# Other start addresses for the tiles of a fused attention and FFN kernel

### Which function is being tuned?

```python
def _L0_cond_ref(x, conditions, weights):
    return jnp.einsum('bct,bcd->bdt', x, weights[conditions])

def _L0_attn_ref(x, W_qkv, W_out):          # 4 x 512 rows, 256 channels
    q, k, v = jnp.split(x @ W_qkv.T, 3, axis=-1)
    ...
    q, k = phi(q), phi(k)
    out = q * jnp.cumsum(k * v, axis=2) / (q * jnp.cumsum(k, axis=2) + EPS)
    ...
    return out @ W_out.T * HD ** (-0.5)

def _L0_cond2_ref(x, W, A, Bm, scalings, adapter_idx):
    H = jnp.einsum('btd,od->bto', x, W)
    xa = jnp.einsum('btd,brd->btr', x, A[adapter_idx])
    delta = jnp.einsum('btr,bor->bto', xa, Bm[adapter_idx]) * scalings[adapter_idx][:, None, None]
    return H + delta

def _L0_ffn_ref(x, w_gate, w_up, w_down):
    h = silu(x @ w_gate) * (x @ w_up)
    return _sparsify_2to4(h) @ w_down

x = x + _L0_attn_ref(_L0_cond_ref(x, ...), ...)
x = x + _L0_ffn_ref(_L0_cond2_ref(x, ...), ...)
```

### Which lines change?

The small index and scalar tiles, which lay behind the large ones or between them, are allocated first, followed by a tile `shelf` of 64 floats per partition that nothing uses. `lscale`, `lid` and `eps` become columns of one tile `scalars`. `first_cond`, which is used only at the start, becomes a view of `silu`. No instruction is added or taken away, and all keep their order and shapes.

```diff
+        cidx = sb("cidx", [P, 1], I32)
+        aidx = sb("aidx", [P, B], I32)
+        scalars = sb("scalars", [P, 3])
+        lscale, lid, eps = (scalars[:, n:n + 1] for n in range(3))
+        fidx = sb("fidx", [P, GRP + 1], I32)
+        frow = sb("frow", [P, GRP], I32)
+        sb("shelf", [P, 64])
         qkv_hi, qkv_lo = (sb(f"qkv_{s}", [P, KH, 3 * T], F32R) for s in ("hi", "lo"))
         wo_hi, wo_lo = (sb(f"wo_{s}", [P, KH, T], F32R) for s in ("hi", "lo"))
...
         kcs = sb("kcs", [P, KH, NT])
         guess = expo
-        eps = sb("eps", [P, 1])
         x1 = sb("x1", [P, KH, NT])
...
         silu = sb("silu", [P, 2, NT])
+        first_cond = silu[:, 0, 0:GRP * C].rearrange("p (g d) -> p g d", g=GRP)
         beats = sb("beats", [P, 2, 2, NT], BF16)
...
         idle = sb("idle", [P, NT], BF16)
-        cidx = sb("cidx", [P, 1], I32)
-        aidx = sb("aidx", [P, B], I32)
-        lscale = sb("lscale", [P, 1])
-        lid = sb("lid", [P, 1])
         lmask = sb("lmask", [P, B])
...
-        first_cond = sb("first_cond", [P, GRP, C])
-        fidx = sb("fidx", [P, GRP + 1], I32)
-        frow = sb("frow", [P, GRP], I32)
```

### Where does the old version spend its time?

How to read it: one execution, slowest core, us unless ns; L and a number is a source line. 1 busy time by engine, 2 the same in 40 slices (tenths; PEclk the granted TensorE clock), 3 DMA queues, 4 the chain that set the end, 5 groups by cost and what they waited for, 6 DMA issues and landing times.

```text
span 454.7 us, 6095 instructions
## 1 busy us (share of the span) xinstructions
PE 441.4 (97%) x1961; PEld 348.9 (77%) x1963; DVE 414.2 (91%) x614; ACT 255.0 (56%) x382; POOL 6.6 (1%) x13
## 2 busy tenths in 40 slices
PE   6997999999999999999999999999999999999996
PEld 2745877788788787887878887887878887888875
DVE  2598699999999999999999899999999999998986
ACT  2456796546834746548645648349465468245331
POOL 5000000000000000000000000000000000000000
PEclk9898999999999999999999999999999999999999
DMA  5861100000310004000130004000130002000101
GB/s 142 292 225 46 53 2 0 1 0 1 96 48 1 0 0 144 0 0 0 49 95 0 0 0 144 0 0 0 45 99 0 0 0 92 0 1 0 46 2 46
DMA packets 16076, 19.02 MB, mean 42 GB/s; under 512 B 5265, under 2 KB 10961, under 8 KB 16065
## 3 DMA queue, kind: packets, MB, share of 16 engines
q1 hardware_dynamic: 15088, 17.44, 11.6%
q10 hardware_dynamic: 704, 0.85, 0.7%
q0 software_dynamic: 272, 0.59, 0.4%
HBM read 14.23 MB, written 4.65 MB: 42 GB/s over the span
## 4 chain that ended last, share of the span: by engine, by line
PE 88%; DVE 8%; issue 1%; DMA 1%; POOL 1%; ACT 1%; DVEq 0%
PE front_ps L319 10%; PE front_ps L320 9%; PE front_ps L321 9%; PE gate_ps L319 7%; PE gate_ps L321 7%; PE gate_ps L320 7%; PE up_ps L320 6%; PE up_ps L321 6%; PE up_ps L319 6%; PE down_ps L319 6%; PE down_ps L321 6%; PE down_ps L320 6%; PE front_ps L342 4%; POOL first_cond L299 1%; DVE hid L937 1%
## 5 line engine op out<-in xcount | busy, mean ns | idle before, releaser
L621 ACT ACTIVATE silu<-gate_ps 128x512 f32<-128x512 f32 x64 | 38.1, 596 | 28.3 <-PE gate_ps L321 27.4
L319 PE MATMUL gate_ps<-h_lo,gate_hi 128*128 128x512 f32 x128 | 51.9, 405 | 0.0
L321 PE MATMUL gate_ps<-h_hi,gate_hi 128*128 128x512 f32 x128 | 50.6, 395 | 0.0
L319 PE MATMUL up_ps<-h_lo,up_hi 128*128 128x512 f32 x128 | 50.6, 395 | 0.0
L321 PE MATMUL up_ps<-h_hi,up_hi 128*128 128x512 f32 x128 | 50.6, 395 | 0.0
L320 PE MATMUL up_ps<-h_hi,up_lo 128*128 128x512 f32 x128 | 50.6, 395 | 0.0
L320 PE MATMUL gate_ps<-h_hi,gate_lo 128*128 128x512 f32 x128 | 50.4, 394 | 0.0
L886 DVE TENSOR_TENSOR hid<-silu,up_ps 128x512 f32<-128x512 f32 x64 | 43.5, 680 | 6.9 <-PE up_ps L321 4.3
L319 PE MATMUL down_ps<-sparse_lo,wd_hi 128*128 128x512 f32 (+1 forms) x128 | 49.3, 385 | 0.0
L634 ACT CAST sparse_hi<-hid 128x1024 fp32r<-128x1024 f32 (+1 forms) x34 | 33.3, 1000 | 28.4 <-DVE hid L937 28.2
L321 PE MATMUL down_ps<-sparse_hi,wd_hi 128*128 128x512 f32 (+1 forms) x128 | 49.0, 383 | 0.0
(11 more groups left out here) (162 smaller groups left out, 937.7 us busy)
## 6 DMA issues: line engine op xcount, KB each, us to landing
xrow<-in_x_rows SPq DMA_DIRECT2D x8, 512.0 KB
xcol<-in_x_cols SPq DMA_DIRECT2D x8, 512.0 KB, 3.7
out_y<-y SPq DMA_DIRECT2D x7, 512.0 KB, 2.8
hid<-in_w_gate SPq DMA_DIRECT2D x1, 1024.0 KB, 4.9
hid<-in_w_up SPq DMA_DIRECT2D x1, 1024.0 KB, 7.1
mag<-in_w_qkv ACTq DMA_DIRECT2D x1, 768.0 KB, 5.0
mag<-in_w_down SPq DMA_DIRECT2D x1, 512.0 KB, 7.8
y<-in_w_down SPq DMA_DIRECT2D x1, 512.0 KB, 10.0
```

Source lines behind the costliest of these rows:

```text
L319: nc.tensor.matmul(ps, w_hi, v_lo, start=start and n == 0, stop=False)
L321: last = nc.tensor.matmul(ps, w_hi, v_hi, start=False, stop=stop and n == len(terms) - 1)
L621: nc.scalar.activation(silu[:, b % 2], gate_ps[b % 2][:], ACT.Silu).then_inc(silu_made, 1)
```

### How fast was the old version?

| what | before |
|---|---|
| time, median of 3 (lowest to highest) | 454.79 us (454.15 to 455.66) |
| span of the profiled execution | 454.7 us |
| TensorE matmul busy, instructions | 441.4 us (97%), 1961 |
| TensorE weight load busy | 348.9 us (77%) |
| VectorE busy | 414.2 us (91%) |
| ScalarE busy | 255.0 us (56%) |
| GpSimd busy | 6.6 us (1%) |
| chain that ended last, by engine | PE 88%, DVE 8%, issue 1%, DMA 1%, POOL 1%, ACT 1% |
| DMA | 19.02 MB, mean 42 GB/s |

### Faster or slower?

The kernel now needs 0.9% less time.

| what | before | after |
|---|---|---|
| time, median (lowest to highest) | 455.23 us (454.15 to 456.03) | 450.75 us (450.06 to 451.21) |
| ratio to before, 95% interval | | 0.991 (0.9885 to 0.9935) |
| span of the profiled execution | 454.7 us | 449.4 us |
| TensorE matmul busy, instructions | 441.4 us, 1961 | 437.0 us, 1961 |
| VectorE busy | 414.2 us | 413.5 us |

What follows compares the result with a forecast made beforehand. TensorE, busy the whole 51.00 us of a loop step, was taken as the bound; 960 matmuls times 6.7 ns save 6.4 us, all on the path, giving 448.6 us, 8 times in 10 between 446.0 and 451.3 us.

Steps and rivals of the forecast that it cites:

- the share of the gain that the other engines would let through: Whole kernel: all 6.4 us lies on TensorE's path; some tenths may return as waits for silu, hid and sparse.
- The cause: Tiles allocated behind `eps`: its 4 bytes move x1, xa and h2 off the common residue, costing 6.7 ns a matmul.
- The rate: Gate and up matmuls start 233 ns apart against 227 ns for down matmuls; the address causes the 6.7 ns.
- Multiples of 1024: xc and sparse: an extra gain if 1024 bytes suit them better is possible, but no row shows it; no size given.
- Weights: Gate, up and down weights lie on the common residue; only 960 matmuls with moving operands behind `eps` were priced.
- The sum, the step that was off: Gate, up, adapter and LoRA matmuls: 120 times 8 tiles is 960, times 6.7 ns is 6.4 us, all on the path.
- VectorE's room: Loop step: VectorE busy 48.74 of 51.00 us, about 2.3 us of room, into which the 0.8 us gain fits.
- The rival: VectorE's bf16 selection tiles or x1: instructions over 5% slower, VectorE becomes the limit, about 457 us; chance of slower 0.03.

### Why was the prediction right, and where it was not?

The prediction was 448.6 us, 446.0 to 451.3, and the time is 450.75 us. The direction and the mechanism were right; one term, the share of the gain that the other engines would let through, was mis-sized.

- **The cause.** The prediction held that the 4 bytes of `eps` had pushed x1, xa and h2 off the start address that the other tiles read by matmuls shared, and that matmuls reading them paid for it. That is the main cause of the measured outcome and was shown: with nothing but `eps` allocated last, in the old layout, x1, xa and h2 start 32 bytes lower, the matmuls that read them follow each other every 227 ns instead of 233, and the kernel took 0.9914 of its time (with the whole change 0.991). A step of the loop was then within 0.04 us of the step with the whole change.
- **The rate.** It computed 6.7 ns a matmul, from 233 ns for gate and up against 227 ns for the down product. After the change the gate and up matmuls follow each other every 227 ns. In the profile that is seen in the distance of the starts, and in the mean duration of 395 ns that became 389 to 390 ns, not in a busy share, which is 97% in both.
- **Multiples of 1024.** It said that no row shows a further gain from them, and none was seen in the rate: starts 128 bytes past such a multiple gave the same 227 ns. By the medians the kernel with only `eps` moved won 3.5 us and the whole change 4.5 us; the intervals of the ratios, 0.9895 to 0.9933 and 0.9885 to 0.9935, don't tell them apart.
- **Weights.** It priced moving operands only. That was no error for this change, since all weights share the common start in both kernels, but it is not the whole: with the weight tiles alone 32 bytes off, every float32r matmul of 512 columns needed 233 ns, the down product too, and the kernel took 457.3 us. Whether each start counts by itself or the difference between the two operands' starts is open, as no run had both off alike.
- **The sum, the step that was off.** 960 matmuls times 6.7 ns gave 6.4 us, all of it was taken to lie on the path, "the per-step gain of 0.8 us fits into VectorE's room", and only some tenths were to return as waits. A step became 0.45 us shorter, not 0.80, and the kernel 4.5 us shorter. VectorE's room, 51.00 less 48.74 us, was a total over the step and said nothing of the place where TensorE needs a result. From the last matmul of the second projection (q0) to the first of the sixth of eight gate and up blocks (block 5) the step takes 22.70 us before and 22.68 us after: a chain of ScalarE and VectorE from the projections through the sums, the logarithm, the exponential and a table load to silu decides its length, and the 0.32 us that 48 faster matmuls won in it came back as waits (for silu 4.8 us in all instead of 2.7). With about 4 us of VectorE's work (the last part of the selection) removed from each step outside this chain, the waits stayed and the step was 51.67 us. With two scans of 1.2 us removed inside the chain, the old layout took 51.97 us a step and 451.19 us in all, the new one 51.10 and 444.01 us: there the change was worth 0.87 us a step and about 7 us in all.
- **The sign was there to be read.** Already before, TensorE's weight loads waited for silu at the end of this very stretch, 2.7 us in ten waits, though the first matmul of block 5 came only 0.07 us late by it. What lies between such a wait and the event that begins its chain is not set by TensorE, however busy it looks. Six steps of the loop with 0.35 us too much credit make 2.1 us, and 450.75 us is 2.15 us above the forecast. That the two agree so closely is chance, as the gain is known only to about 1 us. The time came out inside the range, but near its upper end.
- **The other side.** The rival was that VectorE would become slower on the moved bf16 tiles or on x1. It did not: 413.5 us busy after 414.2.

The Trainium skill, page "SBUF — State Buffer", section "Operand start alignment", says that an operand must start at a multiple of its element size, and that this is about legality and not speed. The runs agree: starts at 160 and at 992 modulo 1024 are multiples of 4, and the kernels run with them. What such a start costs is a matter of speed, here 6.7 ns a matmul.

### What carries over to other kernels?

In this kernel a small tile between large ones slowed down every matmul that reads what is allocated behind it. When groups of matmuls of one shape differ by a few ns between starts, compare the start addresses of both operands, and allocate small tiles last or pad them. When a saving is spread over an engine, price it stretch by stretch: where a stretch ends with a wait for another engine, what is saved on the waiting engine between the start of the other engine's chain and that wait comes back as a longer wait. Two kernels with the same piece of that chain cut out, with and without the change, show what the change would be worth without it.

### What did the runs show of the hardware?

- A 32-byte displacement of the tile of one operand, moving or stationary, of a 128x128 by 128x512 float32r matmul raised the distance of starts from 227 to 233 ns at a granted clock of 1.00 (2.4 GHz). Fast were the pairs with both operands at 0 or both at 128 modulo 1024, slow those with the moving one at 160 and the weights at 128, and with the moving one at 0 and the weights at 992. Starts that are multiples of 64 bytes but not of 128 were not tried, nor float32r operands displaced together, so it is open whether each start counts or the difference of the two. The bf16 matmuls of 128x512 that only keep TensorE busy at the start read both operands from one tile, `idle`. Most of them follow each other every 216 ns, with that tile at 160 (before) and also with it at 0 (after).
- Matmuls with well-placed operands don't reach their rate at once behind badly placed ones. In before the six matmuls of the projection v0 behind a gate and up block started 232 ns apart and those behind them 228; after the change they start 227 ns apart from the first. Between the two kernels with the scans cut, the matmuls that read xc gained 0.09 us a step by this, which with 120 times 6.6 ns, or 0.79 us, gives the 0.87 us.
- The same is seen behind a wait, here in a step of the kernel after the change: behind the matmul at 225.36 us that had waited for silu the next starts are 0.34, 0.24, 0.23, 0.23 us apart and the 0.227 us return with the sixth, behind the one at 222.37 us only after some ten. A wait of TensorE costs a little more than its own length.
